# Three plain aggregation runs: every 44th tile of gathered rows fetched row by row from SyncE, ring of 62 slots and three places

## The diff under test

In each plain run tiles 43, 87, ..., 747 (17 of 782) are no longer gathered by GpSimd. SyncE fetches them, 128 DMAs of one row of 1 KB each, into three places that lie behind the ring, and asks for the next tile's row numbers one tile ahead. The ring has 62 slots instead of 64; tiles keep their number modulo 62. The setup on VectorE makes the slot numbers of those tiles and a table of byte addresses, which is stored and read back.

```diff
-TRING = 64
+TRING = 62
+OWN_TILE = 44
+OWN_TILES = tuple(range(OWN_TILE - 1, T - 1, OWN_TILE))
+OWN_PLACES = 3
 ...
 # setup on VectorE (groups_of, mine, place are [128, 7])
+                quotient(groups_of, tile, OWN_TILE)
+                ch.link(scalar_tensor_tensor(mine, groups_of, -OWN_TILE, tile, mult, add))
+                ch.link(tensor_scalar(mine, mine, OWN_TILE - 1, None, is_equal))
+                quotient(place, groups_of, OWN_PLACES)
 ...
+                ch.link(nc.vector.tensor_tensor(slot_f[:], slot_f[:], place[:], ALU.add))
 ...
+                n = len(OWN_TILES) * OWN_TILE
+                for q, a in enumerate((row0, rows_tile)):
+                    each = a[:, 0:n].rearrange("p (i e) -> p i e", e=OWN_TILE)
+                    nc.vector.tensor_scalar(own_tile[:, q], each[:, :, OWN_TILE - 1:].rearrange("p i e -> p (i e)"),
+                                            4.0 * D, None, ALU.mult)
 ...
 # aggregate
-        rows = sb(f"rows_{name}", [P, TRING, width], FP, c)
+        rows = sb(f"rows_{name}", [P, TRING + OWN_PLACES, width], FP, c)
 ...
                 for t in range(T):
+                    if t in OWN_TILES:
+                        continue
 ...
                     if t >= TRING:
                         pool.wait_ge(step_done, min(t - TRING + NB, S))
 ...
                 after.sp_first(sp)
+                def ask_index(i):
+                    sp.dma_start(own_index[:, i % 2], own_tile_dram[0 if with_deg else 1, :, i:i + 1].rearrange("p o -> o p"),
+                                 allow_slow_non_contiguous=True).then_inc(own_in[i % 2], 16)
+                ask_index(0)
+                for i in range(len(OWN_TILES)):
+                    if i + 1 < len(OWN_TILES):
+                        ask_index(i + 1)
+                    if i >= OWN_PLACES:
+                        sp.wait_ge(step_done, min(OWN_TILES[i - OWN_PLACES] + NB, S))
+                    sp.wait_ge(own_in[i % 2], 16 * (i // 2 + 1))
+                    ask_rows(sp, mybir.EngineType.SP, own_index[:, i % 2], 0, P, LOAD, octets, 4 * D, table.shape[0] - 1,
+                             rows[:, TRING + i % OWN_PLACES, 0:D], own_full[i % OWN_PLACES])
 ...
 # TensorE, before a step's matmul
                         while landed <= tile_by(n):
-                            u, turn = landed % TRING, landed // TRING
-                            pe.wait_ge(slot_full[u], 16 * (base[u] + turn + 1))
+                            if landed in OWN_TILES:
+                                w = OWN_TILES.index(landed)
+                                pe.wait_ge(own_full[w % OWN_PLACES], 16 * P * (w // OWN_PLACES + 1))
+                            else:
+                                turns[landed % TRING] += 1
+                                pe.wait_ge(slot_full[landed % TRING], 16 * turns[landed % TRING])
                             landed += 1
```

More of the change, by code:

```diff
@@ L185, in build @@
     own_src_dram = nc.dram_tensor("own_src_dram", (P, len(OWN_BATCHES)), I32, kind="Internal").ap()
+    own_tile_dram = nc.dram_tensor("own_tile_dram", (2, P, len(OWN_TILES)), I32, kind="Internal").ap()
     src_dram = nc.dram_tensor("src_dram", (P, SP_), I32, kind="Internal").ap()
@@ L219, in steps_and_first_table @@
         odd = sb("odd", [P, SC], FP, c)
+        groups_of, mine, place = (sb(q, [P, SC], FP, c) for q in ("groups_of", "mine", "place"))
         joins = sb("joins", [P, 2, P], FP, c)
@@ L241, in steps_and_first_table @@
         own_src = sb("own_src", [P, len(OWN_BATCHES)], I32, c)
+        own_tile = sb("own_tile", [P, 2, len(OWN_TILES)], I32, c)
         (cleared, constants, made, numbered, edges_in, fields_made, edges_stored, counted, summed, edge_asked, edge_read,
@@ L341, in _ @@
                         sp.dma_start(own_src_dram, own_src[:]).then_inc(whole_out, 16)
+                        for q in range(2):
+                            sp.dma_start(own_tile_dram[q], own_tile[:, q]).then_inc(whole_out, 16)
                         sp.dma_start(src_dram, rows_src[:]).then_inc(whole_out, 16)
@@ L353, in _ @@
                 sp.wait_ge(rows_out, 16 * (1 + H))
-                sp.wait_ge(whole_out, 96)
+                sp.wait_ge(whole_out, 128)
             @block.vector
@@ L449, in _ @@
                                                        op0=ALU.mult, op1=ALU.add))
+                quotient(groups_of, tile, OWN_TILE)
+                ch.link(nc.vector.scalar_tensor_tensor(out=mine[:], in0=groups_of[:], scalar=float(-OWN_TILE), in1=tile[:],
+                                                       op0=ALU.mult, op1=ALU.add))
+                ch.link(nc.vector.tensor_scalar(mine[:], mine[:], float(OWN_TILE - 1), None, ALU.is_equal))
+                quotient(place, groups_of, OWN_PLACES)
+                ch.link(nc.vector.scalar_tensor_tensor(out=place[:], in0=place[:], scalar=float(-OWN_PLACES), in1=groups_of[:],
+                                                       op0=ALU.mult, op1=ALU.add))
+                ch.link(nc.vector.scalar_tensor_tensor(out=place[:], in0=place[:], scalar=float(TRING), in1=slot_f[:],
+                                                       op0=ALU.add, op1=ALU.subtract))
+                ch.link(nc.vector.tensor_tensor(place[:], place[:], mine[:], ALU.mult))
+                ch.link(nc.vector.tensor_tensor(slot_f[:], slot_f[:], place[:], ALU.add))
                 ch.link(nc.vector.tensor_tensor(ind0[:], ind0[:], ordered[:, 0:NB].unsqueeze(1).to_broadcast([P, SC, NB]),
@@ L640, in build @@
     why_row = "row numbers are made from src and etype as the gathers' are"
-    why_slot = "slots are numbers modulo TRING"
+    why_slot = "slots are numbers modulo TRING, or TRING and a number modulo OWN_PLACES"
     def ask_rows(eng, of, numbers, lo, hi, load, flat, size, last, place, full):
@@ L645, in ask_rows @@
             _, at = nc.values_load_multi_w_load_instructions(
-                numbers[:, lane:lane + load], engines=[of], min_val=0, max_val=last * size,
+                numbers[:, lane:min(lane + load, hi)], engines=[of], min_val=0, max_val=last * size,
                 skip_runtime_bounds_check_because=why_row)
@@ L663, in aggregate @@
         width = D + 1 if with_deg else D
-        rows = sb(f"rows_{name}", [P, TRING, width], FP, c)
+        rows = sb(f"rows_{name}", [P, TRING + OWN_PLACES, width], FP, c)
+        own_index = sb(f"own_index_{name}", [1, 2, P], I32, c)
+        octets = table.bitcast(BYTE).rearrange("r b -> (r b)")
+        own_in = [sem(f"own_in_{name}{u}") for u in range(2)]
+        own_full = [sem(f"own_full_{name}{u}") for u in range(OWN_PLACES)]
         hot = sb(f"hot_{name}", [P, nbuf, u8, P], FP, c)
@@ L670, in aggregate @@
         for j in range(TRING):
-            used[j] += len(range(j, T, TRING))
+            used[j] += sum(1 for t in range(j, T, TRING) if t not in OWN_TILES)
         count = ps[7][:, 0:P]
@@ L762, in rows_of @@
                     pe.load(regs, slots[0:1, q * 4:q * 4 + 4])
-                    views = [rows[:, bass.ds(nc.s_assert_within(pe.snap(r), 0, TRING - 1, skip_runtime_bounds_check_because=why_slot), 1),
+                    views = [rows[:, bass.ds(nc.s_assert_within(pe.snap(r), 0, TRING + OWN_PLACES - 1, skip_runtime_bounds_check_because=why_slot), 1),
                                   :].rearrange("p o w -> p (o w)") for r in regs]
@@ L767, in rows_of @@
                     return views
-                landed, ahead = 0, rows_of(0)
+                landed, ahead, turns = 0, rows_of(0), list(base)
                 for m in range(UNITS):
```

## What the kernel has to compute

```python
# layer 0: hx has one row for each node and relation
agg = segment_sum(hx[edge_type, src], dst, num_segments=N)
# layer 1
agg = segment_sum(x[src], dst, num_segments=N)
deg = segment_sum(ones_like(src), dst, num_segments=N)
# layer 2, three times
out = segment_sum(softmax_over_dst(e)[:, :, None] * feat[src], dst, num_segments=N)
# layer 3
out = segment_sum(h[src] * norm[:, None], dst, num_segments=N)
```

## The kernel as it stood

| what | before |
|---|---|
| median of 3 executions | 6722.28 us |
| the profiled execution, its time | 6704.84 us |
| its span in the profile | 6703.0 us |
| busy: PE, DVE, ACT, POOL | 4849.3, 4466.5, 2887.0, 4662.0 us |
| DMA queues: software, share of 16 engines | 34.6% |
| DMA queue q1 (hardware), share of 16 engines | 8.4% |
| plain run a0, first to last gather's start (L686) | 384.0 to 1363.3 us |
| SyncE waiting for TensorE at the end of `aggregate`'s block (L674) | 2969.9 us in 3 waits |
| fetch of a batch's row numbers (own_index_a), issue to landing | 2.5 us |

### Profiler output for the unedited kernel

The page is one execution under the profiler, slowest core; times in us unless marked ns, Lnnn a source line. Parts: engine busy times, 40 slices in busy tenths (PEclk is TensorE's granted clock), DMA queues, the critical chain, the costliest instruction groups (busy, mean ns, idle before and its releaser), DMA issues. The chain is left out here.

```text
span 6703.0 us, 99334 instructions
## 1 busy us (share of the span) xinstructions
PE 4849.3 (72%) x16858; PEld 2865.5 (43%) x16858; DVE 4466.5 (67%) x11760; ACT 2887.0 (43%) x11591; POOL 4662.0 (70%) x4938
## 2 busy tenths in 40 slices
PE   9977777777777757777675777775766777676666
PEld 4445555543444434444443444443444444333333
DVE  5145555555555578888886888886888888555554
ACT  3310000000000057888875888885788887000000
POOL 0057777767777727777776777777777777677776
PEclk9988778777777777878787888887787888767777
DMA  6444444433333345555544555555555553333333
GB/s 207 159 132 119 119 119 119 118 106 106 106 106 106 105 135 143 142 144 142 143 125 124 145 141 143 145 140 150 137 141 144 142 141 107 108 112 112 112 112 105
DMA packets 421891, 864.51 MB, mean 129 GB/s; under 512 B 103949, under 2 KB 246310, under 8 KB 421290
## 3 DMA queue, kind: packets, MB, share of 16 engines
q0 software_dynamic: 231040, 636.59, 34.6%
q1 hardware_dynamic: 151344, 184.21, 8.4%
q10 hardware_dynamic: 38906, 37.37, 1.8%
HBM read 755.70 MB, written 102.08 MB: 128 GB/s over the span
## 5 line engine op out<-in xcount | busy, mean ns | idle before, releaser
L631 POOL DMA_INDIRECT rows_a<-table,rows_src x2454 | 2348.8, 957 | 882.9 <-issue 527.3
L785 PE MATMUL ps<-rows_a,hot_a 128*128 x4980 | 1964.8, 513 | 749.6 <-DMA rows_a<-table,rows_tile_a 311.3
L1958 ACT ACTIVATE rows_a<-rows_a,ex_a 128x64 f32<-128x64 f32 x9588 | 2321.1, 337 | 0.0
L2035 PE MATMUL ps<-rows_a,hot_a 128*128 128x260 f32 x4908 | 1815.1, 490 | 161.0 <-DVE agg L1867 147.4
L729 DVE TENSOR_TENSOR agg<-agg,ps 128x256 f32 (+1 forms) x2490 | 1043.8, 419 | 1288.1 <-PE ps L785 1244.8
L686 POOL DMA_INDIRECT rows_a<-table,rows_tile_a x1500 | 1419.4, 946 | 456.9 <-issue 242.8
L785 PEld LDWEIGHTS ps<-rows_a,hot_a 128*128 128x128 f32 x4980 | 1059.2, 244 | 1574.8 <-DVE agg L729 824.7
L1867 DVE TENSOR_TENSOR agg<-agg,ps 128x260 f32 x2490 | 1037.6, 417 | 318.9 <-PE ps L2035 131.6
L2035 PEld LDWEIGHTS ps<-rows_a,hot_a 128*128 128x128 f32 x4908 | 973.7, 230 | 451.1 <-issue 346.3
L686 POOL DMA_INDIRECT rows_a<-table,row x782 | 742.3, 949 | 238.4 <-issue 140.0
L2125 ACT ACTIVATE root_a<-mv_a,eps 128x1 f32<-128x1 f32 x49 | 14.4, 295 | 973.5 <-DVE mv_a L2148 973.5
(11 more groups left out here) (341 smaller groups left out, 4223.8 us busy)
## 6 DMA issues: line engine op xcount, KB each, us to landing
dstt_a<-dloc_dram SPq DMA_DIRECT2D x156, 512.0 KB
own_a<-table SPq DMA_DIRECT2D x4608, 1.0 KB
table<-ob SPq DMA_DIRECT2D x48, 1024.0 KB, 4.4
rows_a<-table,rows_src POOLq DMA_INDIRECT x2454, 2.8
rows_a<-table,rows_tile_a POOLq DMA_INDIRECT x1500, 2.8
table<-ob_n SPq DMA_DIRECT2D x98, 130.0 KB, 2.8
rows_a<-table,row POOLq DMA_INDIRECT x782, 2.8
x_dram<-cur ACTq DMA_DIRECT2D x1, 6400.0 KB
```

The source lines that it names most:

```text
L631: nc.gpsimd.indirect_dma_start(out=rows[:, n % ring, 0:width], out_offset=None, in_=table, in_offset=bass.IndirectOffsetOnAxis(ap=index[:, ...
L785: nc.tensor.matmul(ps[n % banks][:, 0:width], hot[:, m % nbuf, j, :], mine[n % 4], start=True, stop=True).then_inc(step_done, 1)
L1958: ins = nc.scalar.mul(a, a, ex[:, k % GV, s, h:h + 1])
L2035: nc.tensor.matmul(ps[j % banks][:, 0:W4], hot[:, j, :], step_rows(k, j), start=True, stop=True).then_inc(step_done, 1)
```

## A guess before measuring

The prediction took GpSimd's gathers, one every 1.25 us, to bound each plain run. From 6722.3 us it took 63.8 us for 17 gathers in each of three runs and added 1 us of setup: 6659.5 us, predicted as 6660, range 6645 to 6690.

## On the chip

Change in run time: -0.87%.

The changed kernel takes 6663.43 us (median of 4 executions, 6659.69 to 6665.68) beside 6723.22 us before: a ratio of 0.9913, 95% interval 0.9901 to 0.9925. That is 59.8 us less; the interval reaches from 50 to 67 us.

What follows compares the result with a forecast made beforehand.

Steps and rivals of the forecast that it cites:

- The cause: In each plain run GpSimd's gathers set the pace, one every 1.25 us; removing 17 saves 21.3 us a run.
- The sum: Whole kernel: 6722.3 us before, less 63.8 us for the removed gathers, plus 1 us, gives 6659.5 us.
- 1 us of setup: Before the runs: about a dozen tiny VectorE operations and two small stores add 1 us.
- The ring: In plain runs: with 62 slots a gather waits for step t-13 instead of t-15, already done, so no added wait.
- SyncE's pace: In plain runs: single rows at 0.34 us make about 44 us a tile, within the 54 us of 43 gathers.
- The first tile's fetches: At a plain run's start: SyncE's first tile should be there after about 47 us, wanted some 54 us after.
- The way to a slower kernel: In plain runs: at 0.46 us a row SyncE paces, 1046 us instead of 979, near 6920 us; slower: chance 0.06.

## Review

### Why the prediction was right

**The cause.** A plain run lasts as long as GpSimd's gathers follow one another at 1.25 us, and the change removes 17 of 782 in each of three runs. With SyncE's fetches left in place and the 51 gathers put back, the kernel took 1.0008 times the time before (0.9999 to 1.0018); with these gathers left out and SyncE's fetches left out as well, so that their edges are missing from the sums, 0.9914 (0.9898 to 0.9931), beside 0.9913 (0.9901 to 0.9925) for the change itself. So the missing gathers make the gain, and the fetches lie beside the others.

**The sum.** Forecast were 51 x 1.25 = 63.8 us saved and 1 us of setup, 6660 us in all (6645 to 6690). Measured were 59.8 us and 6663.43 us. In the traces, scaled by the untouched attention passes, the three plain runs lost 63.7 us, and the first gather came 0.3 us later (1.5 us unscaled), where the setup was put at 1 us. The 4 us between 63.7 and 59.8 us lie inside the interval. The traces have 3.2 us of them in the stretches between the runs, one of which alone differs by 6.5 us between the traces of two other kernels; whether the change has a part in them stays open.

**The ring.** That 62 slots instead of 64 wouldn't make GpSimd wait was right: no gather within a plain run had more than 0.5 us of idle on TensorE's account or for nothing visible, and the usual gap is 0.305 us.

**SyncE's pace.** This was the step that was sized wrongly, without harm. A tile was put at 44 us, from a row of the trace with 32 single rows in 10.91 us; it took 49.8 us in the first plain run, a0, and 50.5 to 52.9 us in the other two, a1 and a5. The row that was read starts at the first fetch, after the registers have been loaded, and each group of 32 addresses costs a load of 2.13 us, 8.5 us for a tile's four; the rows themselves went a little faster than was read. The forecast left 10 us of room before the 54 us in which GpSimd makes the 43 gathers between two such tiles; there were 1 to 4 us. That the sum still held is in part luck. The first tile's fetches, forecast some 47 us after the run's start, were all issued only 52 us after it in a0, where the gathers ahead of the tile took 43 x 1.257 = 54 us, and 59 us after it in a1, where SyncE began 10.4 us after the first gather. There TensorE waited 4.0 us for the tile, of 4.1 us in the whole kernel, and GpSimd went on without a pause.

**The way to a slower kernel.** It was said that SyncE would pace the run if a row cost 0.46 us. A row really cost 49.8/128 = 0.39 us in a0, all told, and 0.39 to 0.41 us in the other two runs; 54/128 = 0.42 us is where the two engines meet, so the kernel was nearer to that than forecast. With every 36th tile given to SyncE instead of every 44th, the mechanism appeared: 35 gathers take 44 us, a tile takes 49.9 us or more, TensorE waited 1277.8 us in 63 waits for SyncE's tiles, and the kernel took 7053.87 us, where the one before took 6705.14 us on the same chip.

The Trainium skill says in "Perfetto Trace Analysis", section "DMA Optimizations", that where generating descriptors is the limit, and not the transfers, spreading DMAs over several issuing engines may help. This case agrees: in a0's first 100 us the DMA engines were busy for 0.45 of the time, while GpSimd had the next gather under way after 0.3 us each time, and giving 51 of its gathers to SyncE brought the ratio of 0.9913. The Trainium skill also says in "DMA: Bandwidth & Descriptors", section "Issuing engines are not separate DMA queues", that issuing from several engines only saves the issuing time, usually small beside the transfer. Here the issuing time is not small: 1.25 us for a gather that lands 2.8 us after its issue, and 51 x 1.25 = 64 us of it, beside 59.8 us measured, account for the gain.

### What to carry to other kernels

Where one engine issues DMA after DMA without a pause and the others keep up, a stage lasts about as long as their count times their period, and giving a few of them to an idle queue is worth about those periods (59.8 us for 51 of 1.25 us here), even if that queue needs forty times as long for one (49.8 us beside 1.257 us). The share that can be given away ends where the idle queue's time for one exceeds the period between two; measure that time from start to start of a whole unit, with register loads and waits, in each of the stages (49.8 us in one run and up to 52.9 us in another here), and stay below it, since beyond the limit the stage takes the slow queue's pace (0.9913 at every 44th tile, 1.0522 at every 36th). Before two traces are compared stage by stage, compare a stage that the change doesn't touch.

### What the runs showed of the hardware that was not expected

A load of 32 addresses into SyncE's registers took 2.13 us (1.98 to 3.90), as long as nine or ten row DMAs' issue at 0.223 us. The fetch of a whole tile by SyncE took 49.8 us in a0 and 50.5 to 52.9 us in a1 and a5; why it differs is not shown.

GpSimd's gather had a median of 946 ns in the profiled execution of before and of 949 ns in that of after, and the attention passes, the same in both, took 3184.4 and 3194.4 us. The difference doesn't follow the change: with every 88th tile given to SyncE the gathers were at 946 ns, with all 782 gathers kept at 949 ns. The same kernel before took 6723.22 us beside the change and 6705.14 us beside the experiments, 0.27% less. Differences of this size between two single traces say nothing of a change.
